# The last group of an attention and RWKV kernel in halves, with the group norm's affine part folded into the gate, and a new order of all engines

## The chip, the cores and the metric

The kernel runs on one core of a Trainium2 chip. The metric is the device time of one execution in microseconds; lower is better. Engines are called by their names and by the short ones of the profile: TensorE (PE; its weight loads PEld), VectorE (DVE), ScalarE (ACT), GpSimd (POOL) and SyncE (SP), which only issues DMAs here.

## What is computed

Sixteen sequences of 64 tokens with 256 features pass through two layers, all in float32. The first layer (L0) has self attention, cross attention to a context and an MLP, each behind a layer norm. The second (L1) is an RWKV block. Its end is what this document is about:

```python
out = scan over t of the state  s = a_t + w_t * s      # 32 heads of 8 features
og = ((og - m) / sqrt(va + 1e-05)) * gn_w + gn_b       # group norm over each head
x1 = x + og * g @ Wo.T                                 # g = silu(xg @ Wg.T)
xc = _ln(x1, ln2_w, ln2_b)
sx2 = concat([state[:, 0:1] - xc[:, :1], xc[:, :-1] - xc[:, 1:]])
xk2, xr2 = xc + sx2 * ffn_maa_k, xc + sx2 * ffn_maa_r
rr = sigmoid(xr2 @ Wfr.T)
kk = square(relu(xk2 @ Wfk.T))
result = x1 + rr * (kk @ Wfv.T)
```

## The kernel before

The tokens are worked on in four groups (0 to 3) of 256 tokens, that is four sequences or two tiles of 128 tokens. Every step of the computation is a function per engine, and the table ORDER lists, engine by engine, the order in which an engine runs them. An entry `name.i.n` is part i of the step for group n; on TensorE digits behind a colon are the PSUM banks (of 2 KB per partition, eight in all) it writes. The groups overlap: while one is in attention, the one before it is in the RWKV block. LAST is group 3. There is no group behind it.

Each step waits on semaphores for its inputs. On TensorE `claim` (L619) also waits until a bank's last reader is done; `freed_by` (L525) says who that is. An engine runs its list strictly in order, so a step that waits holds back everything behind it.

A float32 product with 256 moving columns shows as two matmul records in the trace, so 4 products are x8.

The steps of L1 that the change and the prediction touch, for group n:

- `mix` (PE, L801) multiplies the small matrix; `mixing` (DVE, L1314) turns it into xm; `mix_add` (POOL, L1536) adds. There are five of them; number 4 feeds only `gate_in` (PE, L837), the gate.
- `kvr` (PE, L831) makes v, k and r; `kvr_out` (ACT, L1070) copies them out. `spread` (PE, L850) copies v across partitions; for groups 0 to 2 most of this goes by DMA. `kv` (DVE, L1339) multiplies by k, `scan` (L1355) runs the recurrence and `prod` (L1365) multiplies by r, eight times each. `wkv_sum` (PE, L861) sums them up.
- `bonus_value` (DVE, L1334) and `heads_out` (DVE, L1372) add the bonus. `heads_turn` (PE, L874) centres each head, `square` (ACT, L1102) and `head_sums` (DVE, L1380) give the variance, 11 `newton` steps (DVE, L1391) its inverse root, and `head_norm` (DVE, L1419) scales.
- `gate_tanh` (ACT, L1084) and `gating` (DVE, L1330) make the gate, twice its value: silu as (tanh + 1) times x.
- `y_turn` (PE, L882) transposes, `y_out` (ACT, L1109) applies gn_w and gn_b, `gated` (DVE, L1428) multiplies by half the gate, `wkv_out` (PE, L886) multiplies by Wo and `wkv_residual` (DVE, L1433) adds.
- Layer norm: `norm_stats`, `norm_moments`, `norm_var` (DVE, L1168 to L1211), `rsqrt` (POOL, L1491), `norm` (DVE, L1213), `norm_turn` (PE, L682), `normed` (ACT, L943), which writes xe.
- `shift` (DVE, L1283), `lerp_key` and `lerp_gate` (DVE, L1302, L1308), then `ffn_key_last` (PE, L895), `ffn_relu` (ACT, L1128), `ffn_square` (DVE, L1439), `ffn_gate` (PE, L903), `ffn_tanh` (ACT, L1136), `ffn_value` (PE, L907) and `finish` (DVE, L1445), and `store` (SP, L557).

`warm` (PE, L672) is a product whose result nobody reads. Before, there are five, at the start of the kernel.

On ScalarE a function such as exp or gelu needs its table; where the next function is in another table, an ACT_TABLE_LOAD is put ahead of it.

Some buffers share memory: `squares, yT, sx_ffn = xr, xk, kk` (L453). So yT appears in the trace as xk, and the shift of the last layer norm as kk.

## Time and profile before

| what | us |
|---|---|
| median of 3 runs | 348.92 |
| the runs | 346.64 to 351.35 |
| the profiled execution's own time | 348.22 |
| its span, first to last instruction | 346.1 |
| mean granted TensorE clock, of full | 0.956 |
| TensorE busy | 306.4 |
| VectorE busy | 257.8 |
| ScalarE busy | 170.8 |
| GpSimd busy | 112.3 |

Times in the trace count from the start of the span. Durations come from this one execution; its own time is 2.1 us longer than its span. The granted clock is a share: 1.00 is 2.4 GHz, 0.50 is 1.2 GHz. A busy TensorE is one with matmuls in flight, at either clock. What stands in brackets behind a row is the time for which the engine had been idle before it, and what released it.

### The profile page before, as it was taken

To read this page: it belongs to the slowest core of one execution; us is meant where nothing else is said; L and a number is where in the kernel's file an instruction comes from. 1 tells how busy PE (TensorE), PEld (TensorE's weight loads), DVE (VectorE), ACT (ScalarE), POOL (GpSimd) and SP (SyncE) were. 2 spreads that over 40 slices of the span, in tenths; PEclk is the share of its full clock that TensorE was granted. 3 is DMA by queue.
4 is the path that set the end of the run, shared out by engine and by line. 5 is a ranking of instruction groups with operands and counts; after the bars stand their busy time and mean duration, and the time that the engine had idled before them with its cause. 6 is when DMAs were issued, how large, how long until landed. Compare 5 with 4: busy or idle time off the path is not lost. (4 is left out here: it accounts for less than half of the span.)

```text
span 346.1 us, 6260 instructions
## 1 busy us (share of the span) xinstructions
PE 306.4 (89%) x2342; PEld 229.5 (66%) x2342; DVE 257.8 (74%) x527; ACT 170.8 (49%) x349; POOL 112.3 (32%) x117
## 2 busy tenths in 40 slices
PE   6889797999999999899999999999999589588455
PEld 2668686789667877677887797768658455325343
DVE  3186794593569999979999698897986863997442
ACT  2685768688157437456656765644452224201110
POOL 5064762360271060198224203564300104201000
PEclk9999999999999999999999999989999879969858
DMA  7585500000043000007100000070000000000000
GB/s 222 204 306 191 192 4 0 33 0 2 2 132 81 3 0 32 0 3 190 24 2 2 0 3 31 2 208 6 0 2 1 30 0 1 2 0 0 31 0 30
DMA packets 9245, 17.07 MB, mean 49 GB/s; under 512 B 2176, under 2 KB 5504, under 8 KB 8704
## 3 DMA queue, kind: packets, MB, share of 16 engines
q1 hardware_dynamic: 9216, 16.68, 15.5%
q8 instruction: 18, 0.29, 0.3%
q14 instruction: 11, 0.09, 0.1%
HBM read 14.84 MB, written 1.84 MB: 48 GB/s over the span
## 5 line engine op out<-in xcount | busy, mean ns | idle before, releaser
L638 PE MATMUL bank<-hT,W 128*128 128x256 f32 x224 | 52.2, 384 | 3.5 <-ACT hT L956 2.6
L638 PEld LDWEIGHTS bank<-hT,W 128*128 128x128 f32 x224 | 41.5, 190 | 12.9 <-ACT hT L956 7.6
L1363 DVE TENSOR_TENSOR_SCAN wkv<-dec,wkv 128x512 f32<-128x512 f32 x32 | 39.5, 1260 | 0.4 <-ACT dec L1068 0.4
L638 PE MATMUL bank<-xm,W 128*128 128x256 f32 (+1 forms) x144 | 36.0, 393 | 1.4 <-POOL xm L1540 1.4
L1523 POOL TENSOR_TENSOR probs<-probs,mask1b 128x512 f32<-128x512 f32 x16 | 22.7, 1437 | 39.3 <-DVE probs L1232 39.3
L1540 POOL TENSOR_TENSOR xm<-xm,xe 128x512 f32<-128x512 f32 x20 | 23.9, 1222 | 31.2 <-DVE xm L1326 31.2
L638 PEld LDWEIGHTS bank<-xm,W 128*128 128x128 f32 (+1 forms) x144 | 25.8, 188 | 11.0 <-POOL xm L1540 3.9
L638 PE MATMUL bank<-W,hidden 128*128 128x256 f32 x128 | 30.1, 382 | 0.0
L1232 DVE TENSOR_TENSOR probs<-bank,mask 128x512 f32<-128x512 f32 x32 | 20.6, 681 | 11.1 <-PE bank L638 5.9
L638 PEld LDWEIGHTS bank<-W,hidden 128*128 128x128 f32 x128 | 23.8, 190 | 4.8 <-issue 1.8
L1243 DVE TENSOR_TENSOR probs<-probs,row_max 128x512 f32<-128x512 f32 x32 | 26.0, 833 | 0.2
L1497 POOL TENSOR_TENSOR rstd<-var_eps,minus_half 128x2 f32<-128x2 f32 x8 | 5.6, 696 | 63.1 <-DVE var_eps L1206 63.1
L1523 POOL TENSOR_TENSOR probs<-probs,mask2b 128x512 f32<-128x512 f32 x16 | 21.6, 1376 | 8.6 <-DVE probs L1232 8.6
L1237 DVE TENSOR_REDUCE row_max<-probs 128x8 f32<-128x512 f32 x32 | 21.5, 678 | 3.3 <-POOL probs L1523 3.1
L1326 DVE SCALAR_TENSOR_TENSOR xm<-bank,V,sx 128x256 f32<-128x256 f32 x40 | 16.5, 475 | 8.4 <-PE bank L638 8.3
L1017 ACT ACTIVATE probs<-probs 128x512 f32<-128x512 f32 x32 | 19.5, 629 | 4.0 <-DVE probs L1243 3.6
L1370 DVE TENSOR_TENSOR wkv<-wkv,rT 128x512 f32<-128x512 f32 x32 | 21.0, 682 | 0.6 <-ACT rT L1082 0.5
L1022 ACT ACTIVATE probs<-bank 128x512 f32<-128x512 f32 x32 | 17.8, 591 | 4.7 <-PE bank L744 4.6
L744 PE MATMUL bank<-C,probs 128*128 128x128 f32 x128 | 18.4, 282 | 0.9 <-ACT probs L1017 0.7
L638 PE MATMUL bank<-v_bd,probs 128*64 128x34 f32 x512 | 17.9, 226 | 1.3 <-ACT probs L1022 1.3
L638 PEld LDWEIGHTS bank<-v_bd,probs 128*64 128x64 f32 x512 | 16.4, 137 | 4.0 <-issue 2.2
L1107 ACT ACTIVATE xr<-bank 128x512 f32<-128x512 f32 x4 | 2.4, 597 | 33.5 <-PE bank L638 33.5
(131 smaller groups left out, 599.2 us busy)
## 6 DMA issues: line engine op xcount, KB each, us to landing
wkv<-v_rows SPq DMA_DIRECT2D x18, 256.0 KB, 4.3
W<-weights_dram SPq DMA_DIRECT2D x1, 2048.0 KB, 7.6
W<-weights_dram SPq DMA_DIRECT2D x2, 1024.0 KB, 4.9
W<-weights_dram SPq DMA_DIRECT2D x1, 1280.0 KB, 7.3
x_in<-x_in_dram SPq DMA_DIRECT2D x4, 256.0 KB, 2.8
ctx_in<-ctxT_dram SPq DMA_DIRECT2D x4, 256.0 KB, 3.6
out_dram<-result SPq DMA_DIRECT2D x4, 256.0 KB, 2.2
W<-weights_dram SPq DMA_DIRECT2D x1, 768.0 KB, 6.6
```

The costliest lines, as they stand in the source:

```text
L638: return nc.tensor.matmul(o, lhsT, rhs, start=start, stop=stop, **kw)
L744: last = nc.tensor.transpose(ps[:, c * P:(c + 1) * P], probs[:, n % 2, i % RG, 2 * c:2 * c + 2, :].rearrange("p c k -> p (c k)"), ident)
L1017: A(probs[:, n % 2, i % RG], probs[:, n % 2, i % RG], ACT.Exp).then_inc(s_exped[n % 2], 1)
L1022: A(probs[:, n % 2, i % RG].rearrange("p c k -> p (c k)"), bank(f"probsT{i}", n), ACT.Copy).then_inc(s_pt_ev[n % 2], 1)
L1232: v.tensor_tensor(pr, ps, mask_of(a, n, mask1, mask2), ALU.mult).then_inc(s_masked[n % 2], 1)
L1237: v.tensor_reduce(row_max[:, n % 2, r, :], probs[:, n % 2, r], AX_X, ALU.max).then_inc(s_maxed[n % 2], 1)
L1243: v.tensor_tensor(probs[:, n % 2, r], probs[:, n % 2, r], row_max[:, n % 2, r, :].unsqueeze(2).broadcast_to([P, 8, SEQ]), ALU.subtract).th ...
L1326: last = v.scalar_tensor_tensor(xm[:, f, h, cols(n)], ps[:, h, :], vec("maa_stack", 2 * f + h), sx[:, h, cols(n)], ALU.add, ALU.mult)
L1363: v.tensor_tensor_scan(line, lines(dec, n), line, 0.0, ALU.mult, ALU.add).then_inc(s_scanned, 1)
L1370: v.tensor_tensor(lines(wkv[:, j], n), lines(wkv[:, j], n), in_line(rT, n), ALU.mult).then_inc(s_prod, 1)
L1523: g.tensor_tensor(pr, pr, mask_of(a, n, mask1b, mask2b), ALU.add).then_inc(s_biased[n % 2], 1)
L1540: g.tensor_tensor(tokens(xm[:, f]), tokens(xm[:, f]), xe[:, 0, :, 1:], ALU.add).then_inc(s_mix_done, 1)
```

## The change

Six things change.

1. The affine part of the group norm, for the last group. og * g @ Wo is split as (y * (gn_w * g)) @ Wo + (gn_b * g) @ Wo. `fold` (ACT) makes the second operand, gn_b times half the gate, in xl, and scales the gate in place by gn_w half; half_gn holds the halved vectors. `wkv_fold` (PE) multiplies the second operand by Wo into the two banks of the output product ahead of time. `gated_last` (DVE) then multiplies straight out of the transposes' bank, half by half, and `wkv_out` adds to what `wkv_fold` left. `y_out` and `gated` are gone for this group.
2. Steps by tile or half for the last group: `wkv_out` signals by tile, `residual_last` takes a tile, `normed` signals by half, `shift_last` and `lerp_key_last` take a half of the features, `ffn_key_last` and `ffn_value` start with the half that is there, `finish_last` and `store_last` take a tile.
3. Two products more that nobody reads, warm.5 and warm.6, of 512 columns, before and behind the last `norm_turn`.
4. A new order for all engines and new banks, over the whole kernel. `gating.0.3` now stands ahead of `bonus_value.0.3`, `mixing.4.3` between the kv steps, `gate_in.0.3` ahead of `wkv_sum.0.3`.
5. `finish.0.2`, of the group before the last, stands behind `gated_last` and ahead of `residual_last`.
6. ScalarE loads a table 9 times instead of 13.

The diff, without the order table and with the rest cut to its core:

```diff
-WARM_FIRST, WARM = 5, 5
+WARM_FIRST, WARM = 5, 7
...
+        half_gn = sb("half_gn", P, 2 * HALF)
...
+        freed_by["yT_last"] = (s_y, 1, 2)
+        freed_by["norm_last"] = (s_l1_h[1], 1, 2)
...
+            def store_last(t):
+                sp.wait_ge(s_result, LAST + 1 + t)
+                first = (GROUPS - 1) * T + t * P
+                sp.dma_start(out[first:first + P, :], result[:, t, :]).then_inc(s_out_stored, 16)
...
             def wkv_out(_, n):
                 until(s_y, n + 1)
                 until(s_w_loaded[5], 16)
-                tokens_out(claim("wkv_out", n), "Wo", feat(yT, n), cols_=width(n)).then_inc(s_wo_mm, 1)
+                if n == LAST:
+                    for k in range(HALF):
+                        until(s_y, n + 1 + k)
+                        for t in range(TT):
+                            last = mm(banks[BANKS["wkv_out", n][t]][:, 0:E], yT[:, k, t * P:(t + 1) * P], w("Wo", k, 0, E), False, k == HALF - 1,
+                                      skip_group_check=True)
+                            if k == HALF - 1:
+                                last.then_inc(s_wo_mm, 1)
+                else:
+                    tokens_out(claim("wkv_out", n), "Wo", feat(yT, n), cols_=width(n)).then_inc(s_wo_mm, 1)
+
+            def wkv_fold(_, n):
+
+                until(s_affine, n + 1)
+                until(s_w_loaded[5], 16)
+                ps = [claim("wkv_out", n, t) for t in range(TT)]
+                for t in range(TT):
+                    for k in range(HALF):
+                        mm(ps[t][:, 0:E], xl[:, k, t * P:(t + 1) * P], w("Wo", k, 0, E), k == 0, False, skip_group_check=True)
...
             def ffn_key_last(_, n):
-                until(s_key_in, n + 1)
-                for m in range(HALF):
-                    ps = claim("ffn_key_last", n, m)
-                    for k in range(HALF):
-                        last = mm(ps[:, 0:width(n)], w("Wfk", k, m * P, (m + 1) * P), xk[:, k, cols(n)], k == 0, k == HALF - 1)
-                    last.then_inc(s_fk_last, 1)
+                ps = [claim("ffn_key_last", n, m) for m in range(HALF)]
+                for k in range(HALF):
+                    until(s_key_in, n + 1 + k)
+                    for m in range(HALF):
+                        last = mm(ps[m][:, 0:width(n)], w("Wfk", k, m * P, (m + 1) * P), xk[:, k, cols(n)], k == 0, k == HALF - 1)
+                        if k == HALF - 1:
+                            last.then_inc(s_fk_last, 1)
...
             def ffn_value(_, n):
                 if n == LAST:
-                    ps = by_tile(claim("ffn_value", n), n)
+                    ps = [claim("ffn_value", n, t) for t in range(TT)]
                     for k in range(HALF):
                         until(s_kk_last, k + 1)
-                        for i, t in enumerate(range(TT)[tiles(n)]):
-                            last = mm(ps[:, i, :], kk[:, k, t * P:(t + 1) * P], w("Wfv", k, 0, E), i == k == 0, k == HALF - 1,
-                                      skip_group_check=True)
-                    last.then_inc(s_fv_mm, 1)
+                        for t in range(TT):
+                            last = mm(ps[t][:, 0:E], kk[:, k, t * P:(t + 1) * P], w("Wfv", k, 0, E), k == 0, k == HALF - 1)
+                            if k == HALF - 1:
+                                last.then_inc(s_fv_mm, 1)
                 else:
...
+                        if h == HALF - 1 or use == "norm_last":
+                            last.then_inc(s_l1_h[i - 3], 1)
...
+            def fold(_, n):
+
+                act.wait_ge(s_gate, n + 1)
+                act.wait_ge(s_xl_mm, n + 1)
+                act.wait_ge(s_init_heads, 1)
+                for h in range(HALF):
+                    last = A(xl[:, h, cols(n)], gate[:, h, cols(n)], ACT.Copy, scale=half_gn[:, HALF + h:HALF + h + 1])
+                last.then_inc(s_affine, 1)
+                for h in range(HALF):
+                    last = A(gate[:, h, cols(n)], gate[:, h, cols(n)], ACT.Copy, scale=half_gn[:, h:h + 1])
+                last.then_inc(s_affine, 1)
...
+                    if i == 4 and n == LAST and t:
+                        dve.wait_ge(s_x1_done, n + 1 + t)
...
+            def shift_last(h, n):
+
+                dve.wait_ge(s_l1_h[1], n + 1 + h)
+                dve.wait_ge(s_l1_edge[1], n + 1)
+                if old(n):
+                    dve.wait_ge(s_fv_mm, old(n))
+                at = slice(h * GB, h * GB + GB)
+                v.tensor_tensor(tokens(sx_ffn[:, :, :])[:, at, :], xe[:, 1, at, 0:SEQ], xe[:, 1, at, 1:], ALU.subtract).then_inc(s_diff[1], 1)
+
+            def lerp_key_last(h, n):
+                dve.wait_ge(s_diff[1], n + 1 + h)
+                if old(n):
+                    dve.wait_ge(s_fk_mm, old(n))
+                at = slice(h * GB, h * GB + GB)
+                v.scalar_tensor_tensor(tokens(xk[:, :, :])[:, at, :], tokens(sx_ffn[:, :, :])[:, at, :], vec("mix_k", h), xe[:, 1, at, 1:],
+                                       ALU.mult, ALU.add).then_inc(s_key_in, 1)
...
+            def gated_last(h, n):
+                dve.wait_ge(s_yT_mm, n + 1)
+                dve.wait_ge(s_affine, n + 2)
+                if old(n):
+                    dve.wait_ge(s_wo_mm, old(n))
+                    dve.wait_ge(s_fk_mm, old(n))
+                v.tensor_tensor(yT[:, h, cols(n)], by_half(bank("yT_last", n), n)[:, h, :], gate[:, h, cols(n)], ALU.mult).then_inc(s_y, 1)
...
+            def residual_last(t, n):
+                dve.wait_ge(s_wo_mm, n + 1 + t)
+                if old(n):
+                    dve.wait_ge(s_result, old(n))
+                v.tensor_tensor(x1[:, t, :], bank("wkv_out", n, t)[:, 0:E], x_mid[:, group(n) % 2, t, :], ALU.add).then_inc(s_x1_done, 1)
...
+            def finish_last(t, n):
+                at = result[:, t, :]
+                dve.wait_ge(s_fv_mm, n + 1 + t)
+                dve.wait_ge(s_fr_ev, n + 1)
+                v.scalar_tensor_tensor(at, at, 1.0, bank("ffn_value", n, t)[:, 0:E], ALU.add, ALU.mult).then_inc(s_fv_ev, 1)
+                dve.wait_ge(s_fv_ev, n + 1 + t)
+                v.scalar_tensor_tensor(at, at, 0.5, x1[:, t, :], ALU.mult, ALU.add).then_inc(s_result, 1)
...
-                    last = v.tensor_scalar(u_heads[:, h, :], head_ones, vec("u", h), None, ALU.mult)
-                last.then_inc(s_init_heads, 1)
+                    v.tensor_scalar(u_heads[:, h, :], head_ones, vec("u", h), None, ALU.mult)
+                first = V_AT["gn_w"]
+                v.tensor_scalar(half_gn[:, :], V[:, first:first + 2 * HALF], 0.5, None, ALU.mult).then_inc(s_init_heads, 1)
```

The table changes on all its lines; two of its entries show the kind (the end of TensorE's list):

```diff
-    norm_turn.4.3:7 ffn_key_last.0.3:76 ffn_gate.0.3:7 ffn_value.0.3:6""",
+    wkv_out.0.3 warm.5.0:6 norm_turn.4.3:6 warm.6.0:7 ffn_key_last.0.3:76 ffn_gate.0.3:5 ffn_value.0.3:67""",
```

How the instructions stand, at three places. Before, TensorE ends like this, from the middle of wkv_sum of group 3 on; `W,xr` is ffn_gate, `narrow,W` mix.4.3, `C,y_norm` first heads_turn and then y_turn, `xm,W` gate_in, `W,kk` ffn_value, `W,xk` wkv_out, `xk,W` ffn_key_last:

```order
L638 MATMUL bank<-W,xr 128x256 x4
L638 MATMUL bank<-wkv,C 32x512 x4
L638 MATMUL bank<-narrow,W 128x256 x2
L638 MATMUL bank<-C,y_norm 128x128 x4
L638 MATMUL bank<-xm,W 128x256 x4
L638 MATMUL bank<-W,kk 128x256 x4
L653 MATMUL bank<-C,y_norm 128x128 x4
L638 MATMUL bank<-W,xk 128x256 x4
L653 MATMUL bank<-C,xn 128x128 x4
L638 MATMUL bank<-xk,W 128x256 x4
L638 MATMUL bank<-W,xr 128x256 x4
L638 MATMUL bank<-W,kk 128x256 x4
```


With the change, the same place, from the last wkv_sum on; `W,xl` is wkv_fold and `bank<-C 128x512` a product that nobody reads:

```order
L652 MATMUL bank<-wkv,C 32x512 x4
L652 MATMUL bank<-C,y_norm 128x128 x4
L652 MATMUL bank<-W,xl 128x256 x4
L652 MATMUL bank<-W,kk 128x256 x4
L667 MATMUL bank<-C,y_norm 128x128 x4
L652 MATMUL bank<-W,xk 128x256 x4
L652 MATMUL bank<-C 128x512
L667 MATMUL bank<-C,xn 128x128 x4
L652 MATMUL bank<-C 128x512
L652 MATMUL bank<-xk,W 128x256 x4
L652 MATMUL bank<-W,xr 128x256 x4
L652 MATMUL bank<-W,kk 128x256 x4
```


mix.4.3, gate_in and ffn_gate of group 2 are gone from here, to places ahead of the sums. Four products of wkv_fold take the place of gate_in's four, and one unread product stands on each side of the transposes `C,xn`.

VectorE before, from the last products of group 3 to its gate; the eleven rows of the newton steps between TENSOR_REDUCE and the scaling are left out, so there are two pieces:

```order
L1363 SCALAR_TENSOR_TENSOR wkv<-dec,wkv 128x512
L1370 TENSOR_TENSOR wkv<-wkv,rT 128x512 x2
L1337 TENSOR_TENSOR rk<-bank,vT 128x512
L1378 TENSOR_TENSOR y_norm<-bank,rk 128x512
L1326 SCALAR_TENSOR_TENSOR xm<-bank,V,sx 128x256 x2
L1384 TENSOR_REDUCE nw<-xr 128x64
```


and, from the scaling on,

```order
L1424 TENSOR_TENSOR y_norm<-bank,nw 128x512
L1332 SCALAR_TENSOR_TENSOR gate<-gate,bank 128x512
L1431 SCALAR_TENSOR_TENSOR xk<-xk,gate 128x512
L1449 SCALAR_TENSOR_TENSOR result<-result,bank 128x512
L1451 SCALAR_TENSOR_TENSOR result<-result,x 128x512
L1437 TENSOR_TENSOR x<-bank,x_mid 128x512
L1184 BN_STATS stats<-x 128x6 x2
```


With the change, the same two pieces:

```order
L1430 SCALAR_TENSOR_TENSOR wkv<-dec,wkv 128x512
L1437 TENSOR_TENSOR wkv<-wkv,rT 128x512 x2
L1399 SCALAR_TENSOR_TENSOR gate<-gate,bank 128x512
L1404 TENSOR_TENSOR rk<-bank,vT 128x512
L1445 TENSOR_TENSOR y_norm<-bank,rk 128x512
L1451 TENSOR_REDUCE nw<-xr 128x64
```


and

```order
L1491 TENSOR_TENSOR y_norm<-bank,nw 128x512
L1501 TENSOR_TENSOR xk<-bank,gate 128x256 x2
L1530 SCALAR_TENSOR_TENSOR result<-result,bank 128x512
L1532 SCALAR_TENSOR_TENSOR result<-result,x 128x512
L1512 TENSOR_TENSOR x<-bank,x_mid 128x256 x2
L1234 BN_STATS stats<-x 128x6 x2
```


The gate's operation (`gate<-gate,bank`) moved from behind the scaling to the last products. The pair `xm<-bank,V,sx` (mixing.4.3) left this place. Behind the scaling the gate's multiplication and the residual are now two halves each, and the two `result` operations, the finish of group 2, stand between them as before.

ScalarE before, around the gelus of group 0:

```order
L956 ACTIVATE hT<-bank,V 128x256 x2
L1038 ACT_TABLE_LOAD
L1038 ACTIVATE hidden<-bank,V 128x256 x4
L1012 ACTIVATE v_bd<-bank 64x2x8x16 x4
L1038 ACTIVATE hidden<-bank,V 128x256 x2
L1017 ACT_TABLE_LOAD
L1017 ACTIVATE probs<-probs 128x512
L1038 ACT_TABLE_LOAD
L1038 ACTIVATE hidden<-bank,V 128x256 x2
L1017 ACT_TABLE_LOAD
L1017 ACTIVATE probs<-probs 128x512
```


With the change:

```order
L990 ACTIVATE hT<-bank,V 128x256 x2
L1074 ACT_TABLE_LOAD
L1074 ACTIVATE hidden<-bank,V 128x256 x4
L1016 ACTIVATE xn<-x_in,bias_mean,rstd 128x256 x2
L1074 ACTIVATE hidden<-bank,V 128x256 x2
L1048 ACTIVATE v_bd<-bank 64x2x8x16 x4
L1074 ACTIVATE hidden<-bank,V 128x256 x2
L1053 ACT_TABLE_LOAD
L1053 ACTIVATE probs<-probs 128x512 x4
```


The exps (`probs<-probs`) stood between the gelus (`hidden<-bank,V`) and now stand behind them: two table loads where there were four. It is the same in group 2.

## Rows read from the trace of the kernel before

**Rows 1.** The page, busy time of TensorE and its granted clock in 40 slices.
```profile
PE 306.4 (89%) x2342; PEld 229.5 (66%) x2342; DVE 257.8 (74%) x527; ACT 170.8 (49%) x349; POOL 112.3 (32%) x117
...
PEclk9999999999999999999999999989999879969858
```

**Rows 2.** Busy time by stretch: from:to, length, engines, PEclk, DMA share, GB/s.
```profile
0.00:60.00 60.00, 50.38 (x572) 39.33 (x573) 36.70 (x81) 38.02 (x79) 28.52 (x35) 1.00 0.47 161
60.00:275.00 215.00, 206.89 (x1590) 160.51 (x1590) 178.60 (x366) 118.69 (x245) 74.48 (x74) 0.99 0.12 32
...
300.00:312.13 12.13, 8.80 (x27) 2.94 (x25) 12.13 (x16) 0.00 (x0) 0.00 (x0) 0.72 0.00 0
...
322.46:326.05 3.59, 3.55 (x8) 2.52 (x8) 1.24 (x2) 0.00 (x0) 0.00 (x0) 0.56 0.22 73
326.05:329.62 3.57, 0.00 (x0) 0.00 (x0) 2.60 (x8) 0.00 (x0) 0.70 (x1) 0.92 0.01 2
329.62:333.49 3.87, 1.11 (x4) 0.72 (x5) 1.63 (x4) 1.02 (x2) 0.00 (x0) 0.50 0.00 0
333.49:339.90 6.41, 6.41 (x16) 5.17 (x17) 1.59 (x4) 0.77 (x2) 0.00 (x0) 0.55 0.00 0
339.90:341.80 1.90, 1.89 (x9) 1.33 (x7) 0.00 (x0) 0.60 (x1) 0.00 (x0) 1.00 0.00 0
```

**Rows 3.** The timeline, VectorE in the last group: start, duration, what, [idle before].
```profile
292.68 1.27 DVE L1353 TENSOR_TENSOR wkv<-bank,kT 128x504 f32<-128x504 f32 x2 [5.61 <-ACT kT L1082]
...
295.94 2.33 DVE L1363 TENSOR_TENSOR_SCAN wkv<-dec,wkv 128x512 f32<-128x512 f32 x2
...
311.45 0.68 DVE L1337 TENSOR_TENSOR rk<-bank,vT 128x512 f32<-128x512 f32 x1
312.71 0.69 DVE L1378 TENSOR_TENSOR y_norm<-bank,rk 128x512 f32<-128x512 f32 x1 [0.58 <-PE bank L638]
313.73 0.87 DVE L1326 SCALAR_TENSOR_TENSOR xm<-bank,V,sx 128x256 f32<-128x256 f32 x2 [0.33 <-PE bank L638]
315.44 1.01 DVE L1384 TENSOR_REDUCE nw<-xr 128x64 f32<-128x512 f32 x1 [0.84 <-ACT xr L1107]
```

**Rows 4.** The timeline, all engines, from 319.97 us to the end.
```profile
319.97 0.66 PE L653 MATMUL bank<-C,y_norm 128*128 128x128 f32 x4 [0.34 <-DVE y_norm L1424]
320.66 1.02 ACT L1116 ACTIVATE xk<-bank,V 128x256 f32<-128x256 f32 x2 [1.64 <-PE bank L653]
321.72 0.69 DVE L1431 SCALAR_TENSOR_TENSOR xk<-xk,gate 128x512 f32<-128x512 f32 x1 [1.21 <-ACT xk L1116]
322.33 0.68 DVE L1449 SCALAR_TENSOR_TENSOR result<-result,bank 128x512 f32<-128x512 f32 x1
...
322.46 3.55 PE L638 MATMUL bank<-W,xk 128*128 128x256 f32 x8 [1.84 <-DVE xk L1431]
...
326.05 0.69 DVE L1437 TENSOR_TENSOR x<-bank,x_mid 128x512 f32<-128x512 f32 x1 [2.32 <-PE bank L638]
326.78 0.75 DVE L1184 BATCH_NORM_STATS2 stats<-x 128x6 f32<-128x256 f32 x2
...
329.62 1.11 PE L653 MATMUL bank<-C,xn 128*128 128x128 f32 x4 [3.61 <-DVE xn L1220]
330.78 1.02 ACT L969 ACTIVATE xe<-bank,V 128x256 f32<-128x256 f32 x2 [9.09 <-PE bank L653]
...
333.49 3.78 PE L638 MATMUL bank<-xk,W 128*128 128x256 f32 x8 [2.75 <-DVE xk L1279]
...
337.72 0.42 DVE L1443 TENSOR_TENSOR kk<-kk 128x256 f32<-128x256 f32 x1 [1.28 <-ACT kk L1134]
```

**Rows 5.** The timeline, ScalarE around 74 us.
```profile
73.65 1.28 ACT L1017 ACT_TABLE_LOAD   x1
74.94 0.63 ACT L1017 ACTIVATE probs<-probs 128x512 f32<-128x512 f32 x1
```

**Rows 6.** The timeline, SyncE's queue at the end.
```profile
343.27 0.37 SPq L560 DMA_DIRECT2D out_dram<-result  x1
```

241 lines of the change are left out of this document (124 added, 117 removed).

## Prediction

> **What bounds the kernel now.** I read the page first. TensorE is busy 306.4 of 346.1 us, and its granted clock is full except near the end [rows 1]. The table of stretches splits this. From 60 to 275 us TensorE is busy 206.89 of 215 us: that part is bound by TensorE, and no order of the same work can save more than its 8.1 us of idle time. From 300 to 312.13 us VectorE is busy without a break, 12.13 of 12.13 us: the scan of the last group. From 322.46 us the last group runs alone, each engine waiting for the one before it; the granted clock there is 0.56, 0.92, 0.50, 0.55, then 1.00 [rows 2]. The timeline of that end is a chain, 319.97 to 343.24 us, followed by the store [rows 4, 6]. The change aims at this chain.
>
> The profiled execution took 348.22 us, 0.7 below the median of the runs, 348.92; all terms are set against 348.22.
>
> **1. The scan stretch: +0.5 us.** Two steps move into or before it. mixing.4.3 (two instructions, 0.87) stood behind the head sum's input at 313.73, in a gap in which VectorE had to wait for TensorE and ScalarE anyway (313.40 to 315.44) [rows 3]; now it stands between the kv steps, on a full VectorE: +0.87, and nothing comes back from the gap. gating.0.3 (a 128x512 operation, 0.68 as at 311.45) moves from behind head_norm to the end of the products; there VectorE waited 0.58 for TensorE before 312.71, so it costs 0.10. Against this the kT product now stands ahead of spread.0 on TensorE, and kT is what the first kv waited for, 5.61 us [rows 3]; I value that at 0.5, between nothing and the 1 us or so of a short TensorE step (0.66 and 1.11 for four transposes [rows 4]). Sum +0.5; bounds 0 and +1.55 (nothing hidden). lerp_gate.0.2 moves from ahead of the mixing of group 3 into it (0.87), before the 5.61 us wait, which hides it.
>
> **2. Fold: 0.** ScalarE gets four 128x256 activations ahead of square, 0.4 to 0.5 us each (two take 1.02 at 320.66 [rows 4]), 2.0 in all. They start when gating ends and must be done when the heads product is. Between lie bonus_value 0.68, the addition 0.69 and the heads product, which ends about 1.4 after the addition (the square's output is waited for until 315.44, and the addition ended at 313.40) [rows 3]: 2.8 us of cover. Without it: up to +2.0. TensorE gets four products 128x256, 1.89 at full clock (as the last four, [rows 2]), behind the heads product; gate_in, an equal step, leaves that place for the scan stretch, where TensorE idles 3.3 of 12.13 us [rows 2]. So: 0.
>
> **3. From the y transpose to the statistics: -2.85.** Before: the transposes end at 320.63, the statistics start at 326.78, 6.15 us later: affine 1.02, gate 0.69, product 3.55 at a clock of 0.56, residual 0.69 [rows 2, 4]. After: two half gates (a 128x256 operation takes 0.42 [rows 4], 0.45 with its gap), 0.90; finish.0.2, two operations of 0.69, now stands ahead of the residuals and has lost the cover of the 3.55 us product, 1.40; two half residuals 0.90; with the first wait 3.3. TensorE starts 0.5 behind the transposes; at full clock six of its eight records are through at 1.9, before finish ends. So 3.3 against 6.15. At half clock the product ends at 0.5 + 3.55 and the statistics start at 4.55: -1.6. TensorE now has only short gaps before this product, where before it idled 1.84 us [rows 4], so I take full clock and keep -1.6 as the bound.
>
> The VectorE page of the Trainium skill (VectorE: DVE Perf Modes, the section on the TRN2 errata) speaks against cutting: each instruction pays a fixed latency once, so many small tiles pay it often. Here it shows as 0.69 for 512 columns against 0.42 for 256, some 0.15 us a cut; with the cut shift and the cut finish that is five cuts, 0.75 us, which the sums of this text hold already.
>
> **4. Statistics to norm_turn: 0.** The same instructions, 326.78 to 329.62, and transposes at half clock, 1.11. warm.5 runs behind wkv_out, and at 512 columns takes 0.95 at full clock; after it TensorE still idles about 2.5 us, so I expect the fall of the clock as today (0.92 on average from 326.05, 0.50 afterwards, with no product running [rows 2]). If it does not fall: 0.66 for 1.11, -0.45.
>
> **5. norm_turn to the key product: -0.86.** Before, 330.73 to 333.49, 2.76: two activations 1.02, shift 0.69, lerp 0.87 [rows 4]. In halves the first is ready after 0.51 + 0.42 + 0.44 and four gaps, 1.55. But warm.6 stands between: a 128x256 product takes 0.945 at half clock (3.78 for four [rows 4]), so 512 columns 1.89. Start at 1.9, not 2.76. At full clock 1.55: -1.2.
>
> **6. Key product to the last value product: -1.23.** Before, 333.49 to 341.80, 8.3 us, of which 6.41 at 0.55 [rows 2]. The clock came back about 5.8 us into unbroken work. With warm.6 the unbroken work begins with norm_turn, 3.0 us before the key product, so it should come back 2.8 us into it. Twelve products need 5.67 at full clock; 2.8 us at half do 1.4 of it: 2.8 + 4.27 = 7.07. Bounds: 0, and 5.67 (-2.63). The second half of lerp_key (ready at 2.4) and lerp_gate (3.3) are early at half clock, and cost at most 0.1 at full.
>
> **7. Finish and store: -0.5.** The two halves hide the first finish, but four cut operations end about where two whole ones did: -0.1. The last store has 128 KB instead of 256 and was issued at 343.27 with 2.83 us to the span's end [rows 6]: -0.4, bounds 0 and -0.5.
>
> **8. The order before 275 us: 0.** ScalarE has 9 table loads for 13. One takes 1.28, and the next activation follows 0.01 later [rows 5]: 5.1 us less on ScalarE, which is busy 118.69 of 215 while TensorE hardly idles [rows 2]. Bounds: -5.1 (all four on the path), and above, the fourth case below.
>
> The page on ScalarE (ScalarE: Activation LUTs, What ACT_TABLE_LOAD costs) adds a drain of 1.38 us to each 1.28, which would make it 10.6 us; the rows show no such drain, so 5.1 stands.
>
> **Sum:** +0.5 - 2.85 - 0.86 - 1.23 - 0.5 = -4.9: 348.22 - 4.9 = 343.3 us.
>
> **Rivals.**
> A. The clock stays at 2.4 GHz to the end, since the two unread products fill gaps. For it: between 326.05 and 329.62 it was 0.92 with nothing running [rows 2]. Against: VectorE's and GpSimd's 2.8 us from statistics to xn stay in one piece. Sum: +0.5 - 2.85 - 0.45 - 1.2 - 2.63 - 0.5 = -7.1: 341.1 us.
> The page TensorE: Matmul & The Clock Gate of the Trainium skill (HAM oscillation) says that an idle gap that is long enough puts the array back to half clock, and that steady work frees it. By that rule the 2.5 us gap decides between A and the forecast; the fall after today's gap agrees.
> B. Little comes of it: the wkv_out product meets the half clock (-1.6), the clock returns as late as today (0), and the scan stretch pays in full (+1.55): +1.55 - 1.6 - 0.86 - 0.5 = -1.4: 346.8 us. For it: clocks of 0.56 and 0.72 today [rows 2]; the phase in which the clock falls is not the kernel's to choose.
> C. Slower: the new order opens idle stretches on TensorE between 60 and 275 us, where now 96% is work. One of 2.5 us also lowers the clock; the slice with digit 8 in mid-kernel [rows 1] lost at most 0.2 of 8.65 us, 1.7. Two of them cost 8.4: 351.7 us. It decides from 4.9 us of new idle time. Against: the same work by the same dependences; the engines' orders differ mostly by neighbours.
>
> **How the numbers follow.** Forecast 0.42, A 0.33, B 0.18, C 0.07. A measurement of this kernel tells about 2% from no change: below 341.9 us is faster, above 355.9 slower. Most of A lies below, and a quarter of the forecast, if table loads or order give a microsecond or two: faster 0.36. Slower is the far part of C: 0.05. Within: 0.59. The range reaches from A with 2.3 us of table loads on the path, 338.8, to B and the near part of C, 348.0.
>
> **What would show it.** Statistics of the last group 3.3 us behind the y transposes (4.5: B); granted clock 0.5 at norm_turn and back to 1.0 in the middle of the key and gate products (1.0 throughout: A); VectorE without a break until about 312.6; square not later than the heads product; TensorE's idle time from 60 to 275 us still near 8 us. The forecast is wrong if that idle time moves by over 3 us, if the scan stretch grows by over 2, or if finish.0.2 is late and warm.5 with it.

## The result, and the profile after

The changed kernel takes 343.79 us, the median of 4 runs (341.71 to 344.93); the kernel before, on the same chip, 347.85 (4 runs, 346.64 to 351.35). The ratio is 0.989, 95% interval 0.984 to 0.994: a gain of about 1%, real but under 2%. The profiled execution took 343.6 us; its span is 341.7 us and its mean granted clock 0.968, against 348.22, 346.1 and 0.956.

The page of the changed kernel, first TensorE's busy time, then its granted clock in 40 slices (answers to [rows 1]):

```profile
PE 308.8 (90%) x2354; PEld 230.4 (67%) x2354; DVE 258.6 (76%) x533; ACT 166.1 (49%) x347; POOL 110.6 (32%) x117
...
PEclk9999999999999999999999999999999965998988
```

The lowest slice stood near the end before (the 39th, 5); besides it there were a 6 at 303 to 311 us, an 8 and a 7 at 268 to 285 and an 8 at 225 to 234. Now the lowest are the 33rd and 34th, 6 and 5, which is 273 to 290 us: ahead of the stretch that the change aims at.

The changed kernel by stretch, with the columns of [rows 2]:

```profile
60.00:275.00 215.00, 207.37 (x1593) 159.91 (x1591) 178.85 (x368) 112.90 (x238) 74.00 (x75) 1.00 0.11 32
275.50:289.10 13.60, 12.30 (x40) 7.82 (x41) 8.19 (x15) 2.11 (x6) 3.77 (x4) 0.50 0.00 0
300.00:312.00 12.00, 6.90 (x27) 3.54 (x26) 12.00 (x16) 2.89 (x5) 1.88 (x1) 0.90 0.00 0
322.96:326.51 3.55, 3.03 (x14) 2.23 (x14) 2.72 (x7) 0.00 (x0) 0.00 (x0) 1.00 0.01 2
326.51:329.34 2.83, 0.47 (x2) 0.00 (x1) 1.89 (x8) 0.00 (x0) 0.70 (x1) 1.00 0.26 93
329.34:331.72 2.38, 2.05 (x6) 0.72 (x7) 1.05 (x3) 1.02 (x2) 0.00 (x0) 0.68 0.00 0
331.72:336.50 4.78, 4.78 (x18) 4.08 (x19) 2.32 (x6) 0.89 (x3) 0.00 (x0) 0.80 0.00 0
```

From 60 to 275 us TensorE idles 7.6 us, as before (8.1). In the end the clock is 1.00 where it was 0.56, and 0.80 where it was 0.55. The second row is what has grown: 13.6 us at half clock with TensorE busy for 12.3 of them.

The same stretch of the kernel before, one row of the same view:

```profile
274.40:281.10 6.70, 4.99 (x14) 2.96 (x15) 4.75 (x13) 2.04 (x4) 0.69 (x1) 0.50 0.00 0
```

Half clock lasted 6.8 us there (274.4 to 281.3). The timeline says what the longer one did. TensorE before (start, duration, what, idle time before):

```profile
274.44 1.12 PE L653 MATMUL bank<-C,xn 128*128 128x128 f32 x4 [2.21 <-DVE xn L1220]
276.76 1.08 PE L653 MATMUL bank<-C,xn 128*128 128x128 f32 x4 [1.20 <-ACT xe L969]
...
283.76 1.99 PE L638 MATMUL bank<-xk,W 128*128 128x256 f32 x8
```

The changed kernel, the same steps and up to the first kv, with the VectorE and GpSimd rows that come up later (`xm<-bank,V,sx` is mixing, `xr<-kk,V,xe` lerp_gate, `xm<-xm,xe` mix_add):

```profile
272.84 0.66 PE L667 MATMUL bank<-C,xn 128*128 128x128 f32 x4 [1.50 <-DVE xn L1270]
...
275.52 1.10 PE L667 MATMUL bank<-C,xn 128*128 128x128 f32 x4 [2.03 <-DVE xn L1270]
...
283.69 1.91 PE L652 MATMUL bank<-narrow,W 32*128 32x256 f32 x4
283.93 2.44 DVE L1393 SCALAR_TENSOR_TENSOR xm<-bank,V,sx 128x256 f32<-128x256 f32 x6 [4.60 <-PE bank L652]
284.88 3.63 POOL L1630 TENSOR_TENSOR xm<-xm,xe 128x512 f32<-128x512 f32 x3 [10.19 <-DVE xm L1393]
...
285.53 3.78 PE L652 MATMUL bank<-xk,W 128*128 128x256 f32 x8
286.29 2.51 DVE L1329 SCALAR_TENSOR_TENSOR xr<-kk,V,xe 128x256 f32<-128x256 f32 x2
...
295.13 1.27 DVE L1420 TENSOR_TENSOR wkv<-bank,kT 128x504 f32<-128x504 f32 x2 [5.55 <-ACT kT L1118]
```

ffn_key of group 2 (`xk,W`) takes 3.78 instead of 1.99, and mix.4.3, which the new order put ahead of it, 1.91 (`narrow,W`). The first kv waits for kT as before, but starts 22.29 us after the transposes at 272.84; before it was 18.24 (274.44 to 292.68). That is 4.05 us given back in this stretch; as it starts 1.6 us earlier than before, the first kv comes 2.45 us later (295.13 for 292.68).

The end of the changed kernel, all engines (answers to [rows 4] and [rows 6]):

```profile
315.19 0.91 ACT L1151 ACTIVATE xl<-gate,half_gn 128x256 f32<-128x256 f32 x2 [10.73 <-DVE gate L1399]
...
316.01 0.89 ACT L1154 ACTIVATE gate<-gate,half_gn 128x256 f32<-128x256 f32 x2
...
317.79 0.60 ACT L1143 ACTIVATE xr<-bank 128x512 f32<-128x512 f32 x1 [0.90 <-PE bank L652]
...
322.96 0.66 PE L667 MATMUL bank<-C,y_norm 128*128 128x128 f32 x4 [1.75 <-DVE y_norm L1491]
323.65 0.76 DVE L1501 TENSOR_TENSOR xk<-bank,gate 128x256 f32<-128x256 f32 x2 [0.75 <-PE bank L667]
...
324.13 1.99 PE L652 MATMUL bank<-W,xk 128*128 128x256 f32 x8 [0.52 <-DVE xk L1501]
...
325.83 0.76 DVE L1512 TENSOR_TENSOR x<-bank,x_mid 128x256 f32<-128x256 f32 x2
325.96 1.02 PE L652 MATMUL bank<-C 128*128 128x512 f32 x2
326.51 0.74 DVE L1234 BATCH_NORM_STATS2 stats<-x 128x6 f32<-128x256 f32 x2
...
329.34 0.65 PE L667 MATMUL bank<-C,xn 128*128 128x128 f32 x4 [2.36 <-DVE xn L1270]
...
329.83 1.55 PE L652 MATMUL bank<-C 128*128 128x512 f32 x2
...
331.72 2.89 PE L652 MATMUL bank<-xk,W 128*128 128x256 f32 x8 [0.34 <-DVE xk L1360]
...
336.18 1.89 PE L652 MATMUL bank<-W,kk 128*128 128x256 f32 x8
...
338.58 1.14 SPq L586 DMA_DIRECT2D out_dram<-result  x2
```

From the y transposes (322.96) to the span's end it is 18.7 us; before it was 26.1 (319.97 to 346.1). The end gained 7.4 us and the net is 4.4, since 3.0 were given back ahead of it. So the question for the runs was a double one: what made the end so much faster, the shorter chain or the clock, and whether the new order is to blame for what was lost at 275.

### The profile page after: what moved, and what is told of

Its sections match the earlier page's. It is cut to its first block, busy times and chain, and to the rows that moved or that the text cites. A ratio compares the mean times of both kernels' runs of the same rounds, so it can differ in the third digit from the quotient of the medians.

```text
span 341.7 us, 6292 instructions
## 1 busy us (share of the span) xinstructions
PE 308.8 (90%) x2354; PEld 230.4 (67%) x2354; DVE 258.6 (76%) x533; ACT 166.1 (49%) x347; POOL 110.6 (32%) x117
## 3 DMA queue, kind: packets, MB, share of 16 engines
HBM read 14.84 MB, written 1.84 MB: 49 GB/s over the span
## 4 chain that ended last, share of the span: by engine, by line
PE 55%; issue 21%; DVE 12%; ACT 6%; POOL 3%; POOLq 0%; DVEq 0%; ACTq 0%
PE bank L652 50%; PE bank L759 3%; PE bank L659 2%; DVE xm L1393 2%; DVE xr L1329 1%; DVE probs L1293 1%; ACT v_bd L1048 1%; ACT hT L990 1%; DVE stats L1234 1%; DVE probs L1282 1%; DVE row_max L1287 1%; POOL probs L1613 1%; POOL rstd L1592 1%; ACT probs L1058 1%; POOL xm L1630 1%
## 5 line engine op out<-in xcount | busy, mean ns | idle before, releaser
L652 PE MATMUL bank<-xm,W 128*128 128x256 f32 (+1 forms) x144 | 35.1, 387 | 0.0
L1613 POOL TENSOR_TENSOR probs<-probs,mask1b 128x512 f32<-128x512 f32 x16 | 21.5, 1370 | 31.6 <-DVE probs L1282 31.6
L1587 POOL TENSOR_TENSOR rstd<-var_eps,minus_half 128x2 f32<-128x2 f32 x8 | 5.6, 694 | 72.8 <-DVE var_eps L1256 72.8
L1293 DVE TENSOR_TENSOR probs<-probs,row_max 128x512 f32<-128x512 f32 x32 | 25.3, 798 | 0.4
L652 PE MATMUL bank<-wkv,C 128*32 128x512 f32 x64 | 16.7, 629 | 5.2 <-DVE wkv L1437 5.1
L1074 ACT ACTIVATE hidden<-bank,V 128x256 f32<-128x256 f32 x32 | 13.3, 470 | 12.5 <-PE bank L652 12.4
L1592 POOL TENSOR_TENSOR rstd<-var_eps,minus_half 128x2 f32<-128x2 f32 x12 | 9.1, 760 | 31.5 <-DVE var_eps L1261 31.5
```

The costliest lines, as they stand in the source:

```text
L652: return nc.tensor.matmul(o, lhsT, rhs, start=start, stop=stop, **kw)
L1293: v.tensor_tensor(probs[:, n % 2, r], probs[:, n % 2, r], row_max[:, n % 2, r, :].unsqueeze(2).broadcast_to([P, 8, SEQ]), ALU.subtract).th ...
L1613: g.tensor_tensor(pr, pr, mask_of(a, n, mask1b, mask2b), ALU.add).then_inc(s_biased[n % 2], 1)
```

## The experiments

Each was timed in five rounds against the kernel before on the same chip. The two exchanges of orders and the two kernels with more gaps filled ran on another chip than the others. There the kernel before took 347.1 us, beside the others 348.0 and 348.1. Between such groups the ratios compare, and the medians only roughly. The diffs leave out the line breaks of the order table. "Gap at 270" means the places around norm_turn.3.3, where TensorE waits for the layer norms of two groups.

**The changed kernel once more.**

> The changed kernel once more, unaltered, so that the others have it beside them on the same chip, and to see a second time where TensorE's clock falls. Theory 1 (the clock): between 272 and 290 us TensorE has about 2 us of idle time in two gaps and falls to half clock near 276; how long it stays there (6.8 us in the kernel before, 13.5 in the changed one) differs from execution to execution, and with it the time by some 2 to 3 us. Expected 343.8, runs between 341.5 and 345. Theory 2 (the order): the slow stretch is a consequence of the new order and is the same in every execution: the runs lie within 1 us, and the profile shows half clock to about 289 us again.

344.0 us (12 runs, 341.62 to 346.63) against 348.0; ratio 0.9905 [0.9866, 0.9944]. The result holds, and its runs spread over 5 us. They go with the clock: 341.6 to 342.3 us at a mean of 0.973, 343.4 to 344.4 at 0.968 to 0.970, 345.3 to 346.6 at 0.960 to 0.965. In this profile the half clock at 275 us is there again (276.4 to 290.1), and four of TensorE's rows in the end differ from the first profile. TensorE of this run:

```profile
324.60 3.47 PE L652 MATMUL bank<-W,xk 128*128 128x256 f32 x8 [0.52 <-DVE xk L1501]
...
331.29 1.11 PE L667 MATMUL bank<-C,xn 128*128 128x128 f32 x4 [2.36 <-DVE xn L1270]
332.20 1.91 PE L652 MATMUL bank<-C 128*128 128x512 f32 x2
334.17 2.12 PE L652 MATMUL bank<-xk,W 128*128 128x256 f32 x8
```

wkv_out at half clock (3.47 for 1.99) is rival B's first price; the key product at nearly full clock (2.12 for 2.89), and 5.57 us from it to the last value product's end, is all of what rival A gave to step 6. Which instructions the half clock meets changes from one execution to the next.

**The gap at 270 filled.** Three more products that nobody reads, as the two at the end:

```diff
-WARM_FIRST, WARM = 5, 7
+WARM_FIRST, WARM = 5, 10
...
-    wkv_out.0.2:7 norm_turn.3.3:7 norm_turn.4.2:7
+    wkv_out.0.2:7 warm.5.0:0 norm_turn.3.3:7 warm.6.0:1 warm.7.0:2 norm_turn.4.2:7
```

> Three more products that nobody reads (512 columns each), one ahead of the last group's first L1 layer norm transposes and two behind them, into TensorE's gaps between 271 and 277 us. Theory 1: the clock does not fall at 276, mixing, key, value and decay products of the last group run at 2.4 GHz, and the 3 us that the changed kernel loses before the kv steps come back: 340.8 us, kv starts about 19 us after those transposes instead of 22. Theory 2: the clock is not what costs the time there (the order of lerp_gate and the extra mix products is), so kv starts as late as now, within 0.5 us, and the time stays 343.8.

338.91 us (6 runs, 338.4 to 339.26); ratio 0.9771 [0.9734, 0.9809], 5.1 us faster than the changed kernel, where 3 had been expected, and the spread falls from 5 us to 0.9. TensorE of this run, and the first kv:

```profile
271.26 1.02 PE L653 MATMUL bank<-C 128*128 128x512 f32 x2
272.93 0.66 PE L668 MATMUL bank<-C,xn 128*128 128x128 f32 x4 [0.64 <-DVE xn L1271]
273.42 1.88 PE L653 MATMUL bank<-C 128*128 128x512 f32 x4
275.62 0.66 PE L668 MATMUL bank<-C,xn 128*128 128x128 f32 x4 [0.31 <-DVE xn L1271]
...
282.02 1.99 PE L653 MATMUL bank<-xk,W 128*128 128x256 f32 x8
...
289.90 1.27 DVE L1421 TENSOR_TENSOR wkv<-bank,kT 128x504 f32<-128x504 f32 x2 [2.97 <-ACT kT L1119]
...
319.53 3.14 PE L653 MATMUL bank<-W,xk 128*128 128x256 f32 x8 [0.52 <-DVE xk L1502]
...
328.27 1.96 PE L653 MATMUL bank<-xk,W 128*128 128x256 f32 x8 [0.87 <-DVE xk L1361]
```

The idle times of 1.50 and 2.03 us are 0.64 and 0.31, the clock stays at 1.00 until 303.1 us, and the first kv starts 16.97 us after the transposes instead of 22.29. What follows: the loss at 275 is the clock's, and it starts in that gap. The last two rows are what the kernels further down are compared with.

**The same three products in the kernel before.** The same edit, in banks 0, 4 and 5.

> The kernel before, with the three unread products of the filled kernel at the same place (one ahead of the last group's first L1 transposes, two behind them) and nothing else. Theory 1 (the clock is a trap of this place in either kernel): the fall at 274.5 us goes, the lora product takes 2.4 us instead of 3.5 and mixing starts 1.5 to 2 us sooner: 346.2. Against the filled changed kernel (338.9) that leaves 7.3 us for the change itself, more than the 4.0 measured between the two unfilled ones, since only the changed one lost 13 us at half clock. Theory 2 (the filling helps the changed kernel alone, by its order): 348.0, no change.

344.98 us (8 runs) against 348.1; ratio 0.9911 [0.9877, 0.9945]. So filling the gap is worth about 3 us there too: 1.84 lie in the stretch itself, 16.40 us instead of 18.24. The two profiles are 4.4 us apart and have the rest elsewhere: wkv_out is at full clock (1.99 for 3.55), and 3.4 us of half clock at 230 us, which cost the kernel before 0.9, are missing. Between the two filled kernels the change is worth 6.1 us by the medians (344.98 to 338.91), against 4.0 between the unfilled. By the ratios, each against its own runs of the kernel before, it is 1.4% or 4.9 us, against 0.95% or 3.3. The direction is the same in both countings, but the intervals of the ratios are near 0.4% to each side, so how much more the change is worth there isn't settled. TensorE of this run, and the first kv:

```profile
273.52 0.66 PE L654 MATMUL bank<-C,xn 128*128 128x128 f32 x4 [1.35 <-DVE xn L1221]
...
289.92 1.27 DVE L1354 TENSOR_TENSOR wkv<-bank,kT 128x504 f32<-128x504 f32 x2 [5.62 <-ACT kT L1083]
...
319.71 1.99 PE L639 MATMUL bank<-W,xk 128*128 128x256 f32 x8 [1.84 <-DVE xk L1432]
...
329.19 3.78 PE L639 MATMUL bank<-xk,W 128*128 128x256 f32 x8 [2.75 <-DVE xk L1280]
```

wkv_out is now at full clock, the key product still wholly at half. The first kv starts at 289.92 us, and in the filled changed kernel at 289.90: with this gap filled in both, everything up to the first kv takes the same time.

**lerp_gate of group 2 moved back** to where it stood before, since its 2.51 us lie ahead of the last mixing:

```diff
-    shift.1.2 lerp_key.0.2 mixing.0.3 mixing.1.3 mixing.2.3 lerp_gate.0.2 mixing.3.3 kv.0.3
+    shift.1.2 lerp_key.0.2 lerp_gate.0.2 mixing.0.3 mixing.1.3 mixing.2.3 mixing.3.3 kv.0.3
```

> lerp_gate of group 2 goes back ahead of the last group's mixing, where it stood in the kernel before. In the changed kernel it takes 2.51 us for two operations that took 0.88, beside GpSimd's mix_add. Theory 1: mixing.3.3 gets ready 2 us earlier but the key product is held by TensorE at half clock, so the kv steps start at the same time: 343.8, no change. Theory 2: this is what delayed the last group, 1.5 to 2.4 us come back: 341.8.

343.97 us (12 runs); ratio 0.9906 [0.9868, 0.9943], against 0.9905 without the edit. No effect that these runs can tell, with an interval of 1.3 us to each side. Only its times are used. The edit was not made in the filled kernel, where the half clock could not have hidden an effect.

**The old order with the new end, and the reverse.** The first has the order of before for all engines up to norm_turn.3.3 and its VectorE, ScalarE and GpSimd neighbours, and the changed kernel's from there. The reverse is the kernel before with the changed kernel's order up to that point. Both edits replace the table's lines alone, at that seam:

```diff
 old order, new end: TensorE
-    y_turn.0.2:7 mlp_down.3.3 wkv_out.0.2:7 norm_turn.3.3:7 norm_turn.4.2:7
+    y_turn.0.2:6 mlp_down.3.3 wkv_out.0.2:6 norm_turn.3.3:7 norm_turn.4.2:7
 new order, old end: TensorE
-    y_turn.0.2:6 mlp_down.3.3 wkv_out.0.2:6 norm_turn.3.3:6 norm_turn.4.2:6
+    y_turn.0.2:7 mlp_down.3.3 wkv_out.0.2:7 norm_turn.3.3:6 norm_turn.4.2:6
```

> All engines in the order of the kernel before until the last group's first L1 layer norm, and from there in the changed kernel's order with its new end. Against the changed kernel (344.0) this undoes the new order of the first 273 us alone. In the two traces that layer norm's transposes start at 274.44 (before) and 272.84 (changed), so the new order is worth 1.6 us: 345.6. Prediction (I had put it at 0): 344.0. A third possibility: the seam of the two orders costs something by itself, above 347.

> The reverse: the changed kernel's order until the last group's first L1 layer norm, then the kernel before with its old end (no fold, no halves, no unread products). If the new order is worth 1.6 us and no more: 348.1 - 1.6 = 346.5. If the whole gain is the end's: 348.1. If the gain comes from the order mostly: 344.5.

The first: 342.84 us (6 runs); ratio 0.9884 [0.985, 0.9918], not slower than the changed kernel. The reverse: 346.53 (12 runs); 0.9982 [0.9953, 1.0011]. So the order ahead of 270 us, with the four table loads fewer, is worth nothing that these runs can tell (for the reverse the interval leaves room for 1.6 us); what stands behind the seam, the end above all, holds the gain. And the reverse has the changed kernel's order up to norm_turn.3.3, yet was at half clock only from 276.4 to 279.9; the old order with the new end was from 275.0 to 281.9.

**Without the two unread products at the end,** first in the changed kernel:

```diff
-    wkv_out.0.3 warm.5.0:6 norm_turn.4.3:6 warm.6.0:7 ffn_key_last.0.3:76
+    wkv_out.0.3 norm_turn.4.3:6 ffn_key_last.0.3:76
```

> Leaves out the two unread products at the end (warm.5 and warm.6) and nothing else; the output is unaffected. My prediction (the clock falls before norm_turn and the second product brings it back sooner): key products start 0.3 us sooner without the product ahead of them, but run at half clock for longer, as in the kernel before (about 8.3 us from key to last value product instead of 6.4): +1.5 us, 345.3. Rival: the unread products keep the clock up through norm_turn (0.65 us for the transposes was measured), and without them transposes, key and gate all run at half: +2.5 to 3, 346.5. Rival: they change nothing, since the phase of the clock decides: 343.8.

344.82 us (12 runs, 343.4 to 345.9); ratio 0.9927 [0.9896, 0.9957], 0.8 over the changed kernel and inside both intervals. This profile has the whole new order, the mixing of group 3 included, and was at half clock only from 277.0 to 280.4 in the stretch, with the first kv 18.55 us after the transposes (272.85 to 291.40) instead of 22.29: the order alone does not make it 13 us.

Then the same edit in the kernel with the gap filled, whose runs spread less:

> The filled changed kernel without warm.5 and warm.6 at the very end. In the unfilled pair this cost 0.8 us with runs that spread by 2.5 to 5 us. If the two products keep the clock up in the end: +3 us (18.1 against 15.1 us from y transposes to the last value product in those traces), 341.9. If they only shift the clock's return: +1, 339.9.

342.36 us (6 runs); 0.984 [0.9801, 0.9879], 3.45 us over 338.91. TensorE of this run:

```profile
328.79 3.75 PE L653 MATMUL bank<-xk,W 128*128 128x256 f32 x8 [1.73 <-DVE xk L1361]
332.33 2.98 PE L653 MATMUL bank<-W,xr 128*128 128x256 f32 x8
```

The clock is at half from 320.9 to 334.5. From the key product's start to that of the value product it takes 6.36 us, against 3.53 with the products (328.27 to 331.80).

**Without the fold,** gap filled. y_out comes back in halves on ScalarE, gated multiplies halves out of yT, wkv_fold is gone:

```diff
-                    last = A(yT[:, h, cols(n)], by_half(bank("yT", n), n)[:, h, :], ACT.Identity, scale=vec("gn_w", h), bias=vec("gn_b", h))
-                last.then_inc(s_affine, 1)
+                    last = A(yT[:, h, cols(n)], by_half(bank("yT_last" if n == LAST else "yT", n), n)[:, h, :], ACT.Identity, scale=vec("gn_w", h), bias=vec("gn_b", h))
+                    if h == HALF - 1 or n == LAST:
+                        last.then_inc(s_affine, 1)
...
-                v.tensor_tensor(yT[:, h, cols(n)], by_half(bank("yT_last", n), n)[:, h, :], gate[:, h, cols(n)], ALU.mult).then_inc(s_y, 1)
+                v.scalar_tensor_tensor(yT[:, h, cols(n)], yT[:, h, cols(n)], 0.5, gate[:, h, cols(n)], ALU.mult, ALU.mult).then_inc(s_y, 1)
```

> The filled changed kernel without the fold: the last group's affine part is done again by ScalarE behind the y transposes, now by halves, and VectorE multiplies by half the gate by halves; wkv_fold's four products are gone. By the serial path of my prediction the first half is ready at 1.0 us behind the transposes instead of 0.5 and the second at 1.5 instead of 0.9: +0.5 us, 339.4. Rival: TensorE, without the four products, idles longer ahead of the y transposes, its clock falls in every execution and the output product runs at half clock: +1.5 to 2, 340.7.

341.66 us (6 runs); 0.9823 [0.9787, 0.9858], 2.75 us over 338.91. TensorE of this run:

```profile
320.07 3.68 PE L653 MATMUL bank<-W,xk 128*128 128x256 f32 x8 [1.12 <-DVE xk L1501]
...
326.97 1.11 PE L668 MATMUL bank<-C,xn 128*128 128x128 f32 x4 [2.36 <-DVE xn L1273]
```

The product starts 1.77 us behind the start of the y transposes, against 1.17 with the fold: 0.6 us of chain. It takes 3.68 us where the filled kernel's took 3.14, and the transposes behind the statistics 1.11 where they took 0.66: the clock's share. In this one pair of profiles the spans differ by 1.8, the medians by 2.75, more than the expectation and its rival had. The edit also takes wkv_fold's four products away, so TensorE idles 3.48 us ahead of the y transposes instead of 1.75. In this pair the clock fell at 320.2 us with and without them, but how much of the 2.75 is the wider wait and how much the 0.6 of chain wasn't separated.

**The key path whole,** gap filled: normed, shift, lerp_key and ffn_key_last in one piece each; the edit of the last of them:

```diff
-                ps = [claim("ffn_key_last", n, m) for m in range(HALF)]
-                for k in range(HALF):
-                    until(s_key_in, n + 1 + k)
-                    for m in range(HALF):
+                until(s_key_in, n + 1)
+                for m in range(HALF):
+                    ps = claim("ffn_key_last", n, m)
+                    for k in range(HALF):
...
```

> The filled changed kernel with normed, shift, lerp_key and the key product of the last group whole again, one signal each. By the prediction the key product starts 2.76 us behind norm_turn instead of 1.7 (the filled kernel's trace), and all behind it is a chain of TensorE products without gaps: +1.0 us, 339.9. Rival: what follows waits for lerp_gate anyway, which ends at about the same time in both, so +0.2, 339.1.

342.27 us (6 runs); 0.9831 [0.9793, 0.9869], 3.4 us over 338.91. TensorE of this run:

```profile
329.45 3.78 PE L652 MATMUL bank<-xk,W 128*128 128x256 f32 x8 [1.16 <-DVE xk L1328]
```

From norm_turn to the key product it takes 3.41 us (326.04 to 329.45) instead of 2.39: 1.0 of chain. The key product then takes 3.78 us instead of 1.96: 1.8 of clock.

The last three differences (unread products, fold, key path) are by medians, against the 338.91 of an earlier group of runs. By the ratios they are smaller: 2.4 us for the unread products, 1.8 for the fold and 2.1 for the halves. The runs of each of the three lie wholly above those of the filled kernel (340.98 at the lowest against 339.26 at the highest), so each is a loss; its size is known to about a microsecond.

**Two more gaps filled.** One unread product behind ffn_value.0.2, in the newton steps' gap; then also three between the sums of the scan:

```diff
-    ffn_value.0.2:6 y_turn.0.3:3
+    ffn_value.0.2:6 warm.8.0:4 y_turn.0.3:3
```

```diff
-    wkv_sum.0.3:5 wkv_sum.1.3 bonus.0.3:0
+    wkv_sum.0.3:5 warm.8.0:1 warm.9.0:2 warm.10.0:4 wkv_sum.1.3 bonus.0.3:0
```

> The filled changed kernel (338.9) with one more unread product behind ffn_value of group 2, in the 1.75 us in which TensorE waits for the last newton steps. In the filled kernel's trace the clock falls at 320.4, in the output product, which takes 3.14 us instead of 1.99. If the product keeps the clock up there: -1.2 us, 337.7. If the fall comes from the longer quiet stretch, not from this gap: 338.9. If it delays the y transposes (it takes 0.95 of 1.75 us): above 339.3.

> The same, and three more unread products behind the first wkv_sum of the last group, where TensorE waits 4 to 5 us for VectorE's scan and its clock falls to half at 303.6 (filled kernel's trace). VectorE is busy without a break in that stretch, so TensorE's clock there should cost nothing but a tenth in the last sums: the time of the kernel with the newton gap filled, within 0.3 us. Rival: since the clock then never falls from 273 us on, the half clock before the heads product goes too and the run gains another 0.5 to 1 us. Rival: the three products (2.8 us) hold up wkv_sum and so the heads: +0.5.

The first: 338.25 us (5 runs, 337.87 to 340.13); 0.9763 [0.9729, 0.9797]. The second: 338.18 (5 runs, 337.44 to 339.74); 0.9756 [0.9724, 0.9787]. TensorE of the first:

```profile
318.16 0.66 PE L669 MATMUL bank<-C,y_norm 128*128 128x128 f32 x4 [0.89 <-DVE y_norm L1493]
319.33 1.99 PE L654 MATMUL bank<-W,xk 128*128 128x256 f32 x8 [0.52 <-DVE xk L1503]
...
326.93 1.97 PE L654 MATMUL bank<-xk,W 128*128 128x256 f32 x8 [0.87 <-DVE xk L1362]
```

Every product of the end is at full clock, and from the y transposes to the last value product's end it takes 14.18 us. Beyond the first filling the median falls by 0.7 us, by the ratios 0.3, and the intervals overlap: a gain isn't shown. In the second kernel the half clock shrinks to 306 to 309.5, where VectorE's scan is the bound; its profile has the y transposes 0.4 us earlier, and the medians don't differ. These two and the one with only the gap at 270 filled are faster than both kernels of this document, by about 5 us than the changed one, by the ratios, and by about 9 than the one before; only the last two lie clear of 2% under the kernel before with their whole interval.

## Why the prediction came out as it did

The forecast was 343.3 us; the profiled execution took 343.6 and the median is 343.79. The total is right, and in part by luck: up to the first kv the kernel lost 2.45 us where a gain of 0.5 was forecast, and from there on it gained 2.4 us more than forecast. So errors of 2.95 and 2.4 us in opposite directions cancelled for the most part; the clock made most of the first and about half of the second. Against the profiled pair:

| step | predicted | measured |
|---|---|---|
| 8, order before 275 us | 0 | -1.6 |
| transposes at 273 to the first kv | (-0.5 for kT) | +4.05 |
| 1, the scan itself | +1.0 | +0.7 |
| 2, fold | 0 | -0.15 |
| 3, y transposes' end to statistics | -2.85 | -3.26 |
| 4, statistics to norm_turn's end | 0 | -0.47 |
| 5, norm_turn to key product | -0.86 | -1.03 |
| 6, key product to value's end | -1.23 | -1.95 |
| 7, finish and store | -0.5 | -0.68 |
| sum | -4.9 | -4.4 |

**Step 1 failed.** It looked at VectorE's list and at kT's place on TensorE, and valued kT's at -0.5. It did not ask what TensorE's clock would be while it makes kT. The price was +4.05 in the stretch. The filled kernels divide it: 5.3 us of clock in the changed kernel (22.29 to 16.97) less 1.8 in the one before (18.24 to 16.40) makes 3.5, and the 0.6 left belongs to step 8. The scan itself, from the first kv to heads_out, grew by 0.69 (20.03 to 20.72), near the +1.0 given to the moved mixing and gating; with both kernels' gap filled it is +1.33 (20.02 to 21.35), inside the bound of 1.55. kT's new place gained nothing: filled, the first kv starts at 289.90 us with the change and at 289.92 without. My sign of a wrong forecast, a scan stretch that grows by over 2 us, did not come in the scan; the loss stood ahead of it, where I had put no sign.

I had rival C for such a loss, but tied it to idle time opened between 60 and 275 us, and that did not come: 7.6 us idle for 8.1. The loss came from gaps that had been there. The gaps are alike in both: before, the clock fell at 274.4 us behind 2.21 us of idle time, after, at 275.6 behind 1.50 and 2.03 with four transposes between them. The half clock then lasted 6.8 us before and 13.6 in both profiles of the changed kernel, but 3.4 us in the kernel that lacks only the end's unread products, 3.4 in that with the new order and the old end, and 6.8 in that with the old order and the new end. The new order is therefore not shown to cause it, and what decides its length in an execution stays open. That filling this idle time prevents the fall is shown twice: the stretch is 5.3 us shorter in the changed kernel and 1.8 in the one before, the medians 5.1 and 3.1. A gap of such length does not bring it every time: with the newton gap filled TensorE idles 2.36 us ahead of norm_turn at 324.54, and the clock is at 1.00 from 311 to 336 us.
The Trainium skill (TensorE: Matmul & The Clock Gate, HAM oscillation) says that a wait between bursts of matmuls, if it is long enough, returns the array to half clock. The filled kernels agree; I had weighed that rule only for the gap at 327 us, and not for the one at 270.

**Step 2 held.** fold's four activations take 1.8 us and end at 316.90; square, at 317.79, waited for the heads product and not for them. From heads_out's end to head_sums it is 1.88, before 2.04.

**Step 3 held.** Two half gates and two half residuals take 0.76 a pair for the 0.90 I gave them, so 2.89 for 3.3. The bound at half clock, 4.55, is what the second profile of the same kernel shows: 4.36. So that the first one had full clock, as forecast, was in part luck. Undoing the fold showed 0.6 us of chain; the rest of its 2.75 is mostly clock by the one pair of profiles, with the wider wait of TensorE in it.

**Steps 4 and 6 were undersized by the clock.** Step 4 expected the fall after the unread product; it came at 330.2 us, behind norm_turn, so the transposes took 0.65 and not 1.11. Step 6 expected half clock until 2.8 us into the key product; full clock came back at 333.6, 1.9 us in. The mechanism was right in the main, a fall around the gap and a return within unbroken work; its phase was not to be had from one trace. Of the 2.2 us by which rival A went beyond the forecast, 1.4 came (0.47, 0.17 and 0.72 in steps 4 to 6).

**Step 5 held,** -1.03 for -0.86: the unread product is at full clock for its first part and ends at 331.38.

**Step 7 held,** -0.68 with bounds of 0 and -0.5; the excess of 0.18 stands in the stretch behind the value product and was not looked into.

**Step 8 held.** The trace has the transposes at 272.84 for 274.44, but the two exchanges of orders gave 0.9982 and 0.9884, so 0 stands as the value that can be told from runs. The traces say where the 1.6 us come from. The profile of the kernel before was at half clock from 230.1 to 233.5 us; the filled kernel before was not, and has the transposes at 273.52, 0.9 earlier. The other 0.7 is a swap on VectorE: the new order has norm.3.3 ahead of norm_stats.4.2, so the first transposes come earlier and TensorE's second wait is longer, and the second transposes stand at 275.62 us in the filled changed kernel and 275.73 in the filled kernel before. The four table loads gained nothing that shows.

The prediction priced the parts by the chain, and the clock by one term of its own. On the filled kernel the two are not apart: undoing the fold costs 2.75 us with 0.6 of chain, the halves of the key path 3.4 with 1.0, the unread products 3.45 with none, and the profiles have longer half clocks for the excess. The three losses sum to 9.6 us by medians and 6.3 by ratios, more than the 6.1 and 4.9 that the whole change is worth there. So they seem to overlap, each bringing back some of the same half clock; the intervals of the ratios are too wide to show it.
